# A ring of 72 image places, 65 kept rows of the transform along h, and outputs in pairs

## The chip, the cores and the metric

One core of one Trainium2 chip runs the whole kernel. The metric is the device time of one execution in microseconds, the median of several timed runs. One more execution was taken with the hardware profiler; the rows below are from it.

## The reference, cut to what matters

The input is x, 4 x 64 images of 256 x 256 values, fp32. Batches are independent; inside a batch of 64 images everything depends on everything. All of it is fp32.

```python
x = x + layer(_gn(x))                   # _gn: statistics over w-groups of 8, all images, all h
# inside layer, for the 64 images of a batch:
xa_n = _inorm(xa)                       # each image by its own mean and variance
k, q = _spec_conv(xa_n, kw), _spec_conv(xa_n, qw)     # 8 + 8 rows of modes along h, 8 along w
v = _spec_conv(xa_n, vw)
dprod = softmax(einsum(q, k) * sqrt(64 * 64))         # 64 x 64, image by image
att = _inorm(einsum(dprod, v)) + xa
att_n = _inorm(att)
mix = _spec_conv(att_n, mix_w)          # 32 + 32 rows along h, 32 modes along w
mixed = _inorm(mix + skip_w * att_n)
out = _inorm(mixed) + att
# _spec_conv: rfft2, keep the low modes, multiply, irfft2
```

An output image is therefore its input image, scaled by a factor for each group of 8 columns, plus the inverse transform of 64 x 32 modes.

## The kernel before

**Data.** Images lie in SBUF as X, 128 partitions by 64 places of 512 values (two rows of h a partition). Y holds the transform along h of all images: for each half of w (c) and for cosine and sine (k) 64 values an image, 256 values in all. The 64 rows u and -u are kept apart though their cosines are equal and their sines differ in sign. Parts of Y that are free at a time also hold S (modes after mixing, L157), powers, scratch of the attention and, as AHEAD, the first eight images of the next batch.

**Stages of a batch.** `forward` (L381, PE) transforms two images along h: eight matmuls with the image as weights and the table FWD (128 columns) streamed; ScalarE copies the result to Y (`keep_y`, L599) and squares the images (`square`), DVE sums the squares. An fp32 matmul shows as two instructions on PE, so an image has eight. `attend` (L483 for PE, L984 for DVE) is the part in which nothing is loaded or stored but the images ahead: statistics, low modes, attention, coefficients, and between their steps the transform along w of all modes (`raw_modes` L402, four groups of 16 images, then `turn_modes` L413, powers, weighing and sums). `warm` are matmuls whose result nobody reads. `produce` (L548, L727, L1202) then goes in steps of four images (u = 0 to 15, a quad): `inverse_h` (L426) for the next step, ScalarE's `keep_t`, `inverse_w` (L441) for two pairs of images, and DVE's `finish` (L1190), which adds the transform from PSUM to the scaled image in X. GpSimd scales the images before that (`scale_x`, L864), one by one; DVE does two of them itself (3 and 7), in the last batch twelve (every fourth from 19). The factors are made by `alphas` (L857, GpSimd) and `add_one` (L652, ScalarE) for eight images at a time; `place` is the order in which C2 has them.

**Overlap of batches.** From step LAG = 3 on, a step also runs `forward` for four images of the next batch, twelve behind the outputs, and three more steps at the end (u = 16 to 18) hold only that. The energies and coefficients of the second part of the images (`energy`, `deviations`, `coefficients`, `spread`, `turn_low`) are worked in from step LAG on too, from step 1 in the last batch. GpSimd waits for them before image 4 x LAG + 12 = 24. The order of each engine is written out by hand, with semaphores.

**Transfers.** All are issued by SyncE, in order. For pair q of images: store it; then (`reload`, L325) wait for the store of pair q - 1 and load the next batch's pair q - 1 into the place. The first eight images of the next batch are loaded in `attend` to AHEAD for the forward transform, and loaded a second time to X, after all others. Pairs 0, 30 and 31 (HALVED) go image by image.

**PSUM.** psY (2 banks) takes the forward transform, psT (2) the inverse along h, psP (3) and psB the outputs of four images. `inverse_w(b, s)` waits until pair s - 2 is out of its banks.

## Time and profile before

| what | value |
|---|---|
| median of 3 timed runs | 622.58 us (621.89 to 622.78) |
| span of the profiled execution | 622.2 us, 0.4 under the median; its own time outside the span is not listed |
| busy: PE, DVE, ScalarE, GpSimd | 580, 485, 363, 329 us |
| moved by DMA | 142.55 MB, 229 GB/s over the span |
| granted TensorE clock, mean | 0.992 |

The span falls into a first load with the forward transform of the first batch (to about 61 us), then for each batch `attend` (some 37 us, next to no transfers) and `produce` (some 112 us with the next batch's forward transform, 66 us in the last batch without). Matmuls are pipelined: a mean of 278 ns is the latency of one, while one starts every 107 ns; so lengths of PE are best read from start to start. A wait is shown with the engine that released it.

### The profile page before, as it was taken

What the parts mean: (1) busy time and instruction counts of PE and PEld (TensorE: products, weight loads), DVE (VectorE), ACT (ScalarE), POOL (GpSimd) and SP (SyncE); (2) the same over time, 40 slices, a digit from 0 to 9 for tenths busy, and PEclk for the clock granted to TensorE, in tenths of its full rate; (3) what the DMA queues carried; (4) which work ended last, traced back from release to release, by engine and by line L of the source; (5) the groups of instructions that cost most, each with busy time, mean ns of one, the idle gap of its engine ahead of it and who ended that gap; (6) DMA issues with size and microseconds to landing.
All of it is one profiled execution on the core that took longest, in us unless ns stands there. A gap on an engine that the chain in (4) does not pass through costs nothing. (4 is left out here: it accounts for less than half of the span.)

```text
span 622.2 us, 13914 instructions
## 1 busy us (share of the span) xinstructions
PE 580.2 (93%) x5104; PEld 476.8 (77%) x5104; DVE 484.8 (78%) x1101; ACT 362.9 (58%) x792; POOL 329.0 (53%) x392
## 2 busy tenths in 40 slices
PE   8999998999999899799999989899999998976995
PEld 8999645899899854699989964579999985454774
DVE  4666787987776779788777768897877767879897
ACT  6888554665666634566666645457576663543431
POOL 0170036959960003995975002596997100379994
PEclk9999999999999999999999999999999999998998
DMA  8993003998899810789899960279999983004788
GB/s 304 323 386 145 1 1 89 330 311 287 298 317 313 303 57 1 236 300 301 292 320 313 303 239 1 68 274 320 301 282 323 321 282 135 1 34 164 268 313 305
DMA packets 75522, 142.55 MB, mean 229 GB/s; under 512 B 6016, under 2 KB 6656, under 8 KB 75456
## 3 DMA queue, kind: packets, MB, share of 16 engines
q1 hardware_dynamic: 75456, 141.67, 67.0%
q8 instruction: 41, 0.67, 0.4%
q14 instruction: 25, 0.20, 0.1%
HBM read 74.54 MB, written 67.11 MB: 228 GB/s over the span
## 5 line engine op out<-in xcount | busy, mean ns | idle before, releaser
L870 POOL TENSOR_TENSOR X<-X,ALPHA 128x512 f32<-128x512 f32 x238 | 248.6, 1081 | 34.0 <-DVE IM L1164 20.8
L389 PE MATMUL psY<-FWD,X 128*128 128x128 f32 x1856 | 223.5, 278 | 5.8 <-DMA X<-in_x 5.7
L389 PEld LDWEIGHTS psY<-FWD,X 128*128 128x128 f32 x1856 | 212.4, 192 | 19.3 <-issue 13.2
L968 DVE TENSOR_REDUCE QP<-SQ 128x32 f32<-128x512 f32 x256 | 162.2, 679 | 50.8 <-ACT SQ L610 50.8
L932 DVE TENSOR_TENSOR X<-X,psP 128x512 f32<-128x512 f32 x192 | 125.0, 682 | 46.7 <-PE psP L451 23.9
L451 PE MATMUL psP<-INVW,T 64*128 64x256 f32 x768 | 141.1, 401 | 14.7 <-DVE X L932 11.0
L610 ACT ACTIVATE SQ<-X 128x512 f32<-128x512 f32 x232 | 132.6, 621 | 11.0 <-DVE Y L939 6.4
L848 POOL TENSOR_TENSOR Y<-Y,OMEGA 128x256 f32<-128x256 f32 x32 | 23.2, 735 | 187.2 <-ACT Y L618 187.2
L636 ACT ACTIVATE T<-psT,BIA,SCL 128x256 f32<-128x256 f32 x128 | 65.3, 560 | 95.8 <-PE psT L436 91.4
L451 PEld LDWEIGHTS psP<-INVW,T 64*128 64x128 f32 x768 | 92.3, 189 | 36.0 <-ACT T L636 16.1
L602 ACT ACTIVATE Y<-psY 128x512 f32<-128x512 f32 x128 | 76.3, 596 | 49.6 <-PE psY L389 49.0
L436 PE MATMUL psT<-INVH,Y 64*128 64x256 f32 x512 | 68.3, 384 | 3.6 <-ACT Y L624 3.6
L451 PE MATMUL psB<-INVW,T 64*128 64x256 f32 x256 | 68.6, 388 | 0.0
L436 PEld LDWEIGHTS psT<-INVH,Y 64*128 64x128 f32 x512 | 52.2, 191 | 8.8 <-ACT Y L624 4.4
L932 DVE TENSOR_TENSOR X<-X,psB 128x512 f32<-128x512 f32 x64 | 43.6, 682 | 2.7 <-POOL X L870 2.0
L451 PEld LDWEIGHTS psB<-INVW,T 64*128 64x128 f32 x256 | 45.6, 187 | 0.0
L853 POOL TENSOR_TENSOR Y<-Y 128x256 f32<-128x256 f32 x32 | 24.4, 768 | 27.5 <-DVE Y L932 27.5
L407 PE MATMUL psT<-Y,GWR 128*64 128x512 f32 x128 | 31.5, 601 | 0.0
L407 PE MATMUL psP<-Y,GWR 128*64 128x512 f32 x128 | 31.5, 602 | 0.0
L389 PEld LDWEIGHTS psY<-FWD,Y 128*128 128x128 f32 x192 | 21.9, 192 | 2.0 <-issue 2.0
L389 PE MATMUL psY<-FWD,Y 128*128 128x128 f32 x192 | 23.0, 278 | 0.0
L623 ACT ACTIVATE Y<-Y 128x128 f32<-128x128 f32 (+2 forms) x44 | 12.9, 294 | 16.3 <-POOL Y L853 8.7
(208 smaller groups left out, 553.9 us busy)
## 6 DMA issues: line engine op xcount, KB each, us to landing
X<-in_x SPq DMA_DIRECT2D x116, 512.0 KB, 5.5
out<-X SPq DMA_DIRECT2D x116, 512.0 KB, 3.9
X<-in_x SPq DMA_DIRECT2D x24, 256.0 KB, 4.6
Y<-in_x SPq DMA_DIRECT2D x6, 1024.0 KB, 5.6
out<-X SPq DMA_DIRECT2D x24, 256.0 KB, 4.5
INVH<-t_inv_h SPq DMA_DIRECT2D x1, 256.0 KB, 9.5
LW<-in_low_w SPq DMA_DIRECT2D x1, 204.0 KB, 7.1
FWD<-t_fwd SPq DMA_DIRECT2D x1, 128.0 KB, 2.0
```

Of the source, the lines that this page charges most:

```text
L389: last = mm(psY[p % 2][:, (2 * i + c) * 128:(2 * i + c + 1) * 128], image(nb, 2 * p + i)[:, a, c * 128:(c + 1) * 128], FWD[:, a, :], start ...
L407: last = mm(psR[m % 2][64 * t:64 * t + 64, :], GWR[:, c, k, :, :].rearrange("p r v -> p (r v)"), Y[:, c, k, 16 * m + 8 * t:16 * m + 8 * t ...
L436: last = mm(psT[h][:, 0:H], S[rows, q, part, :, :].rearrange("p j n -> p (j n)"), INVH[rows, part, :], start=part == 0, stop=part == 1)
L451: last = mm(out_bank(b, 2 * s + i)[:, W * a:W * (a + 1)], T[rows, s % 4, 128 * a:128 * (a + 1)], INVW[rows, :], start=True, stop=True)
L602: nc.scalar.activation(Y[:, :, :, i0:i0 + 3:2, :].rearrange("p c k i u -> p i (c k) u"), psY[p % 2][:, :].rearrange("p (i n u) -> p i n u" ...
L610: nc.scalar.activation(SQ[:, n % RING, :], flat_image(nb, n), ACT.Square).then_inc(squared, 1)
L636: nc.scalar.activation(T[:, p % 4, :], psT[p % 2][:, 0:H], ACT.Identity, bias=BIA[:, p:p + 1], scale=SCL[:, p:p + 1]).then_inc(t_kept, 1)
L848: P.tensor_tensor(v, v, over(OMEGA[:, 0:1], [[0, 4], [0, 2], [1, NV]]), MUL).then_inc(powers_weighted, 1)
L853: P.tensor_tensor(S[:, 2 * g:2 * g + 2, 0, :, :].rearrange("p q j n -> p q (j n)"), w[:, 0, :].rearrange("p (q n) -> p q n", q=2), w[:, 1, ...
L870: P.tensor_tensor(v, v, al, MUL).then_inc(x_scaled, 1)
L932: return V.tensor_tensor(out, a, b, op)
L968: V.tensor_reduce(QP[:, 4 * (k % 2) + place(n) % 4, :], SQ[:, n % RING, :].rearrange("p (a g j) -> p g a j", a=HC, j=GW), AX.XY, ADD).then ...
```

## The change

- **Rows.** FWD has 65 different rows (33 cosines, 32 sines), filled up to 128 columns with zeros. Y keeps 65 values an image and half of w (SHARE). `raw_modes` makes the modes of u and of -1 - u apart, each with half the columns and with every second word of PSUM as output; the table for w gets a third part with the signs of the sines turned. U_ORDER becomes 0, -1, 1, -2, and so on, so the low rows are the first 17. The matmuls of `forward` are as they were.
- **Ring.** X has 72 places. Image n of batch b lies in place (n - 8 b) mod 72 (`slot`). The second loading of eight images and AHEAD are gone; the next batch's images 0 to 7 are loaded at the start of a batch's outputs, image n + 8 when image n has been stored. What shared room with Y has tiles of its own (POW, QT, LATE, SMALL).
- **Steps.** LAG is 2; SECOND = 3 keeps the second part's energies and coefficients where they were.
- **Pairs.** GpSimd scales and DVE adds two images in one instruction (pairs 0, 30 and 31 one by one). DVE scales pair 1 itself, in the last batch pairs 8, 12, ..., 28. ALPHA has its factors twice, once for each row of h, written by `add_one` from a product PROD; C2 is copied in the order of images.

The core of the diff (left out: names that follow from these lines, and the reordering of the small tables):

```diff
-U0 = 8
+SHARE = 2 * NV + 1
 PAIRS, QUADS, NG = IMGS // 2, IMGS // 4, IMGS // 8
 TABLES = 17
-LAG = 3
+LAG = 2
+SECOND = 3
+SPARE = 8
+SLOTS = IMGS + SPARE
 RING = 4
 QRING = 8
-AHEAD = 8
+POWERS = 5
 HALVED = (0, PAIRS - 2, PAIRS - 1)
 SPLIT = 5
 WARM = (2, 3, 5)
+OWN_FIRST, OWN_LAST = (1,), (8, 12, 16, 20, 24, 28)
...
-U_ORDER = np.concatenate([np.arange(-8, 9), np.arange(9, 32), np.arange(-32, -8)])
+U_ORDER = np.stack([np.arange(NV), -1 - np.arange(NV)], 1).reshape(-1)
...
-    fwd = np.zeros((128, HC, 2, NU))
+    fwd = np.zeros((128, HC, 128))
     for a in range(HC):
         h = 2 * p + a
-        fwd[:, a, 0], fwd[:, a, 1] = np.cos(ang(h, u)), np.sin(ang(h, u))
-
-    gw = np.zeros((128, WC, 2, 2, NV))
+        fwd[:, a, 0:NV + 1] = np.cos(ang(h, np.arange(NV + 1)))
+        fwd[:, a, NV + 1:SHARE] = np.sin(ang(h, np.arange(1, NV + 1)))
...
+        gw[:, c, 2, 0], gw[:, c, 2, 1] = si, co
...
-        X = sb("X", [128, IMGS, HC, W])
-        Y = sb("Y", [128, WC, 2, IMGS, NU])
+        X = sb("X", [128, SLOTS, HC, W])
+        Y = sb("Y", [128, WC, IMGS, SHARE])
+        POW = sb("POW", [128, POWERS, 4, NU])
+        QT = sb("QT", [128, 8, IMGS])
+        LATE = sb("LATE", [IMGS, 6 * LOW + IMGS])
+        SMALL = sb("SMALL", [128, 224])
...
-        ALPHA = sb("ALPHA", [128, 2, 8, GROUPS])
+        PROD = sb("PROD", [128, 8, GROUPS])
+        ALPHA = sb("ALPHA", [128, 2, 8, HC, GROUPS])
...
-        S = Y[:, 0, 0, :, :].rearrange("p (q t j) n -> p q t j n", t=2, j=2)
+        Yf = [Y[:, c, :, :].rearrange("p i u -> p (i u)") for c in range(WC)]
+        S = Yf[0][:, 0:IMGS * NU].rearrange("p (q t j n) -> p q t j n", t=2, j=2, n=NU)
...
+        psO = [ctx.enter_context(nc.psum_tensor(f"psO{i}", [128, 2, 512], F32)) for i in range(2)]
+        psP = [psO[0][:, 0, :], psO[0][:, 1, :], psO[1][:, 0, :]]
+        psB = psO[1][:, 1, :]
...
-            return i % 4 == 3 and (i >= 16 if b == B - 1 else i < 8)
+            return i // 2 in (OWN_LAST if b == B - 1 else OWN_FIRST)
...
-            return LAG if b < B - 1 else 1
+            return SECOND if b < B - 1 else 1
...
+        def slot(b, n):
+            return (n - SPARE * b) % SLOTS
+
+        def image(b, n):
+            return X[:, slot(b, n), :, :]
+
+        def flat_images(b, n, size):
+            return Xf[:, slot(b, n):slot(b, n) + size, :]
...
-                if q in HALVED:
-                    sp.wait_ge(store_first[q], 16 * nb)
-                    load_images(nb, 2 * q, 2 * q + 1, load_first[q])
-                    sp.wait_ge(store_done[q], 16 * nb)
-                    load_images(nb, 2 * q + 1, 2 * q + 2, load_done[q])
+                before, times = (q - SPARE // 2, nb) if q >= SPARE // 2 else (q - SPARE // 2 + PAIRS, nb - 1)
+                if times:
+                    if before in HALVED:
+                        sp.wait_ge(store_first[before], 16 * times)
+                    sp.wait_ge(store_done[before], 16 * times)
                 else:
-                    sp.wait_ge(store_done[q], 16 * nb)
-                    load_images(nb, 2 * q, 2 * q + 2, load_done[q])
+                    sp.wait_ge(y_kept, 32 * (nb - 1) + q + 1)
+                    sp.wait_ge(squared, 64 * (nb - 1) + 2 * q + 2)
+                load(nb, q)
...
-                    sp.wait_ge(products, 8 * b + 5)
-                    sp.dma_start(AHEADf[0], x_v[b + 1, :, 0:4, :]).then_inc(ahead_in[0], 16)
-                    sp.wait_ge(energy_part, 10 * b + 8)
-                    sp.dma_start(AHEADf[1], x_v[b + 1, :, 4:8, :]).then_inc(ahead_in[1], 16)
+                    for q in range(SPARE // 2):
+                        reload(b + 1, q)
                 for q in range(PAIRS):
                     store(b, q)
-                    if more and q > AHEAD // 2:
-                        reload(b + 1, q - 1)
-                if more:
-                    reload(b + 1, PAIRS - 1)
-                    for q in range(AHEAD // 2):
-                        reload(b + 1, q)
+                    if more and 0 < q <= PAIRS - SPARE // 2:
+                        reload(b + 1, SPARE // 2 + q - 1)
...
-                    c, k = step // 2, step % 2
-                    for t in range(2):
-                        last = mm(psR[m % 2][64 * t:64 * t + 64, :], GWR[:, c, k, :, :].rearrange("p r v -> p (r v)"),
-                                  Y[:, c, k, 16 * m + 8 * t:16 * m + 8 * t + 8, :],
-                                  start=step == 0, stop=step == 3)
+                    c, k = ((0, 0), (0, 1), (1, 1), (1, 0))[step]
+                    for sign in range(2):
+                        u0, u1 = ((0, NV), (1, NV + 1)) [sign] if k == 0 else ((NV + 1, 2 * NV), (NV + 1, SHARE))[sign]
+                        first = sign + 2 * (k == 1 and sign == 0)
+                        for t in range(2):
+                            i0 = 16 * m + 8 * t
+                            last = mm(psR[m % 2][64 * t:64 * t + 64, :].rearrange("p (i n) -> p i n", n=NU)[:, :, first::2],
+                                      GWR[:, c, k + (k and sign), :, :].rearrange("p r v -> p (r v)"),
+                                      Y[:, c, i0:i0 + 8, u0:u1], start=step == 0 and sign == 0, stop=step == 3 and sign == 1)
...
-                nc.scalar.activation(Y[:, :, :, i0:i0 + 3:2, :].rearrange("p c k i u -> p i (c k) u"),
-                                     psY[p % 2][:, :].rearrange("p (i n u) -> p i n u", i=2, u=NU), ACT.Copy)\
+                nc.scalar.activation(Y[:, :, i0:i0 + 3:2, :].rearrange("p c i u -> p i c u"),
+                                     psY[p % 2][:, :].rearrange("p (i c u) -> p i c u", i=2, c=WC)[:, :, :, 0:SHARE], ACT.Copy)\
...
+                if g >= POWERS:
+                    act.wait_ge(energy_part, 10 * b + g - POWERS + 1)
...
-                al = ALPHA[:, g % 2, :, :].rearrange("p i g -> p (i g)")
-                nc.scalar.activation(al, al, ACT.Identity, bias=ONES[:, 0:1], scale=1.0).then_inc(one_added, 1)
+                nc.scalar.activation(ALPHA[:, g % 2, :, :, :], over(PROD[:, 0, 0:1], [[GROUPS, 8], [0, HC], [1, GROUPS]]),
+                                     ACT.Identity, bias=ONES[:, 0:1], scale=1.0).then_inc(one_added, 1)
...
-            def scale_x(b, i):
-
-                if b and i < AHEAD:
-                    pool.wait_ge(loaded(i), 16 * b + 16)
-                v = X[:, i, :, :].rearrange("p a (g j) -> p a g j", j=GW)
-                al = over(ALPHA[:, i // 8 % 2, place(i) % 8, 0:1], [[0, HC], [1, GROUPS], [0, GW]])
-                P.tensor_tensor(v, v, al, MUL).then_inc(x_scaled, 1)
+            def scale_x(b, i, n):
+
+                s = slot(b, i)
+                v = X[:, s:s + n, :, :].rearrange("p i a (g j) -> p (i a) g j", j=GW)
+                al = over(ALPHA[:, i // 8 % 2, i % 8, 0, 0:1], [[GROUPS, n * HC], [1, GROUPS], [0, GW]])
+                P.tensor_tensor(v, v, al, MUL).then_inc(x_scaled, n)
...
-                        if i == 4 * LAG + 12 and b < B - 1:
+                        if i == 4 * SECOND + 12 and b < B - 1:
...
-                            scale_x(b, i)
+                            if i // 2 in HALVED:
+                                scale_x(b, i, 1)
+                            elif i % 2 == 0:
+                                scale_x(b, i, 2)
...
-            def finish(b, n):
-
-                v = Xf[:, n, :]
+            def finish(b, n, size):
+
+                v = flat_images(b, n, size)
                 if by_vector(b, n):
                     dve.wait_ge(vector_alpha, b + 1 + (n >= 40))
-                    xs = X[:, n, :, :].rearrange("p a (g j) -> p a g j", j=GW)
-                    step(tt(xs, xs, over(factors(n), [[0, HC], [1, GROUPS], [0, GW]]), MUL))
+                    xs = X[:, slot(b, n):slot(b, n) + 2, :, :].rearrange("p i a (g j) -> p (i a) g j", j=GW)
+                    step(tt(xs, xs, over(factors(b, n // 2), [[GROUPS, 2 * HC], [1, GROUPS], [0, GW]]), MUL))
                 else:
-                    dve.wait_ge(x_scaled, scaled_by_pool(b, n) + 1)
-                dve.wait_ge(synth_made, 64 * b + n + 1)
-                tt(v, v, out_bank(b, n)[:, :], ADD).then_inc(out_made, 1)
+                    dve.wait_ge(x_scaled, scaled_by_pool(b, n) + size)
+                dve.wait_ge(synth_made, 64 * b + n + size)
+                tt(v, v, psO[n // 2 % 2][:, n % 2:n % 2 + size, :], ADD).then_inc(out_made, size)
...
-                        for n in range(4 * u, 4 * u + 4):
-                            finish(b, n)
-                            if n % 4 == (2 if more else 1):
+                        for q in (2 * u, 2 * u + 1):
+                            if q in HALVED:
+                                finish(b, 2 * q, 1)
+                                finish(b, 2 * q + 1, 1)
+                            else:
+                                finish(b, 2 * q, 2)
+                            if q % 2 == 0:
```

## Rows read from the trace of the kernel before

**Rows 1.** Busy time of each engine, from the page: busy us (share) xinstructions.
```profile
PE 580.2 (93%) x5104; PEld 476.8 (77%) x5104; DVE 484.8 (78%) x1101; ACT 362.9 (58%) x792; POOL 329.0 (53%) x392
```

**Rows 2.** Busy time in stretches; the first line names the columns.
```profile
core 0: us, PE busy (x) PEld busy (x) DVE busy (x) ACT busy (x) POOL busy (x), PEclk, DMA share, GB/s
260.92:264.15 3.23, 3.06 (x25) 2.36 (x25) 3.15 (x6) 1.53 (x5) 3.23 (x5) 1.00 1.05 405
264.15:346.39 82.24, 82.24 (x766) 74.75 (x764) 64.90 (x116) 54.12 (x108) 59.15 (x59) 1.00 0.91 307
203.05:215.93 12.88, 11.67 (x104) 11.51 (x102) 9.70 (x16) 8.28 (x15) 0.00 (x0) 1.00 0.89 294
352.21:365.52 13.31, 11.90 (x104) 11.58 (x102) 10.06 (x17) 8.28 (x15) 0.00 (x0) 1.00 0.91 308
501.79:515.68 13.89, 12.17 (x104) 11.65 (x102) 10.29 (x17) 8.40 (x15) 0.00 (x0) 1.00 0.84 280
```

**Rows 3.** Timeline (start, length, engine, line), tail of the first batch.
```profile
206.65 7.40 SPq L312 DMA_DIRECT2D X<-in_x  x9
...
210.11 2.02 PE L389 MATMUL psY<-FWD,X 128*128 128x128 f32 x16 [1.21 <-DMA X<-in_x]
```

**Rows 4.** Groups of instructions by line and form: count, busy us, mean ns, idle before.
```profile
L870 POOL TENSOR_TENSOR X<-X,ALPHA 128x512 f32<-128x512 f32 x238 | 248.6, 1081 | 34.0 <-DVE IM L1164 20.8 <-ACT ALPHA L655 13.2
...
L932 DVE TENSOR_TENSOR X<-X,psP 128x512 f32<-128x512 f32 x192 | 125.0, 682 | 46.7 <-PE psP L451 23.9 <-PE psB L451 20.5 <-POOL X L870 2.1
...
L602 ACT ACTIVATE Y<-psY 128x512 f32<-128x512 f32 x128 | 76.3, 596 | 49.6 <-PE psY L389 49.0
...
L848 POOL TENSOR_TENSOR Y<-Y,OMEGA 128x256 f32<-128x256 f32 x32 | 23.2, 735 | 187.2 <-ACT Y L618 187.2
...
L655 ACT ACTIVATE ALPHA<-ALPHA,ONES 128x256 f32<-128x256 f32 x32 | 16.1, 504 | 7.8 <-POOL ALPHA L861 7.7
...
L618 ACT ACTIVATE Y<-psY 128x256 f32<-128x256 f32 x24 | 8.6, 376 | 1.2 <-PE psY L421 1.2
...
L475 PE MATMUL psB<-Y 64*17 64x20 f32 x256 | 5.1, 186 | 0.0
...
L932 DVE TENSOR_TENSOR T<-T,MR 64x32 f32<-64x32 f32 x16 | 2.9, 184 | 0.6
```

**Rows 5.** Timeline, DVE at the end of that tail.
```profile
215.33 1.28 DVE L968 TENSOR_REDUCE QP<-SQ 128x32 f32<-128x512 f32 x2 [0.66 <-ACT SQ L610]
...
216.60 0.37 DVE L987 TENSOR_REDUCE SUMS<-Y 128x2 f32<-128x128 f32 x1
```

**Rows 6.** Timeline, PE in the second batch's attend.
```profile
242.62 2.79 PE L407 MATMUL psP<-Y,GWR 128*64 128x512 f32 x12
245.25 0.23 PE L458 MATMUL psT<-ONES,Y 128*64 128x1 f32 x2
...
248.54 1.27 PE L475 MATMUL psB<-Y 64*17 64x20 f32 x64
```

**Rows 7.** Timeline, DVE and PE at the head of the second batch's outputs.
```profile
256.39 1.87 DVE L932 TENSOR_TENSOR X<-X,psP 128x512 f32<-128x512 f32 x3
...
259.73 0.45 PE L451 MATMUL psP<-INVW,T 64*128 64x256 f32 x1
```

**Rows 8.** Timeline, GpSimd and DVE in the last batch.
```profile
557.77 5.20 POOL L870 TENSOR_TENSOR X<-X,ALPHA 128x512 f32<-128x512 f32 x5
...
593.77 6.26 POOL L870 TENSOR_TENSOR X<-X,ALPHA 128x512 f32<-128x512 f32 x6
...
600.75 12.46 POOL L870 TENSOR_TENSOR X<-X,ALPHA 128x512 f32<-128x512 f32 x12
...
559.93 3.12 DVE L932 TENSOR_TENSOR Y<-FP,ROWS 128x64 f32<-128x64 f32 x1
```

**Rows 9.** Timeline, DVE's loop in the last batch, first and last of ten steps.
```profile
587.13 0.69 DVE L932 TENSOR_TENSOR X<-X,psP 128x512 f32<-128x512 f32 x1 [0.16 <-PE psB L451]
...
617.36 0.69 DVE L932 TENSOR_TENSOR X<-X,psP 128x512 f32<-128x512 f32 x1 [0.16 <-PE psB L451]
```

More of the change, by code:

```diff
@@ L191, in spectral_block @@
         store_first = {q: sem(f"store_first{q}") for q in HALVED}
-        ahead_in = [sem(f"ahead_in{n}") for n in range(2)]
         fwd_in = sem("fwd_in")
@@ L567, in produce @@
                             inverse_h(b, u + 1)
-                        if new and u in (LAG, LAG + 3, LAG + 4):
+                        if new and u in (second(b), second(b) + 3, second(b) + 4):
                             pe.wait_ge(y_kept, 32 * (b + 1) + 2 * (u - LAG) + 2)
@@ L646, in vector_alphas @@
                     act.wait_ge(powers, 8 * b + 8)
-                for i in ((19, 23, 27, 31, 35, 39), (43, 47, 51, 55, 59, 63))[part] if b == B - 1 else (3, 7):
-                    last = nc.scalar.activation(over(factors(i), [[1, GROUPS]]), MR[:, 5, :], ACT.Identity,
-                                                bias=ONES[:, 0:1], scale=C2[:, place(i):place(i) + 1])
+                for q in OWN_LAST[3 * part:3 * part + 3] if b == B - 1 else OWN_FIRST:
+                    for i in range(2):
+                        c2 = C2[:, 2 * q + i:2 * q + i + 1]
+                        last = nc.scalar.activation(over(factors(b, q, i), [[GROUPS, HC], [1, GROUPS]]),
+                                                    over(MR[:, 5, 0:1], [[0, HC], [1, GROUPS]]), ACT.Identity,
+                                                    bias=ONES[:, 0:1], scale=c2)
                 last.then_inc(vector_alpha, 1)
@@ L837, in low_tables @@
                         w = LW[:, n, r, :]
[L838 removed]
+                        setup(P.tensor_tensor(w3[:, 0:1], w[:, 0:1], w[:, 0:1], op))
+                        setup(P.tensor_tensor(w3[:, 1:LU].rearrange("p (u s) -> p u s", s=2), ups(w), back(w), op))
                         if n == 1:
@@ L1250, in low @@
         w1, w2 = np.asarray(w1)[0, 0], np.asarray(w2)[0, 0]
-        rows = np.concatenate([w2, w1, np.zeros((1,) + w1.shape[1:], w1.dtype)])
+        rows = np.concatenate([w2, w1, np.zeros((1,) + w1.shape[1:], w1.dtype)])[U_ORDER[:LU] + 8]
         return rows.transpose(2, 0, 1).reshape(-1)
```

101 lines of the change are left out of this document (45 added, 56 removed).

## Prediction, made before the changed kernel ran

> **What bounds the kernel now.** I read the busy shares first: TensorE (PE) is busy for 580.2 of 622.2 us, VectorE for 484.8, the others for 363 and 329 [rows 1]. A share over the whole span mixes stages, so the second view is the busy time in stretches, cut where the second batch changes its stage [rows 2]. In the twelve steps of four images that carry a forward transform (264.15 to 346.39) PE is busy for 82.24 of 82.24 us with 766 instructions: 107.4 ns each, 6.85 us a step, at a granted clock of 1.00. No other engine, and no transfer, ends a wait of PE there. Work taken off ScalarE, VectorE (DVE) or GpSimd (POOL) in this stretch buys nothing. PE has slack in four places only: the forward-only tail of a batch (the three rows that start at 203.05, 352.21 and 501.79), the first steps after `attend` (up to 264.15), the chain inside `attend`, and the last batch. The change must earn its time in these.
>
> The third view is the timeline of the tail [rows 3]. After the last output of a batch SyncE issues its last nine loads in one stretch of 7.40 us, since each goes into the place that a store has just left, and PE waits 1.21 us for such an image. The tail has 104 instructions, which at 107.4 ns are 11.17 us. It takes 12.88, 13.31 and 13.89 us [rows 2]: 1.71 + 2.14 + 2.72 = 6.57 us are stalls of three tails.
>
> **The change part by part.** Durations are those of the profiled execution, whose span is 622.2 us; the three timed runs have a median of 622.58, 0.4 more. The sum is of differences, so I take it from the median.
>
> 1. *Ring of 72 places.* The load of image n of the next batch now goes into the place of image n - 8 of this one, and the first eight images lie in free places. A step then needs images whose places were stored four steps earlier where it was three (with LAG = 2). The last loads are issued after pair 28 is stored, three pairs ahead of the end. The 6.3 MB that were loaded twice (2.1 MB a batch, 142.55 against 136.3 MB) fell into `attend`, where nothing else moves: worth nothing. The tail stalls go: **-6.6** (bounds -6.6 and -3.3, if half of them was the queue and not the order). What is late next there is PE itself. Traffic of a full step stays at 2.1 MB in 6.85 us; the row shows 307 GB/s, and 405 GB/s in the step before it [rows 2], so the transfers have room.
>
> 2. *LAG 3 to 2.* One step without and one with only the forward part become one with both: 3.23 us (the stretch from 260.92 [rows 2]) and 34 x 107.4 ns = 3.65 us make 6.88, and the joint step takes 6.85. So the overlap by itself gives **-0.1** for three batches: PE was full in both parts. SECOND stays at 3, so energies and coefficients of part two keep their step, and the wait that holds GpSimd back for them (image 24) too. `forward` now waits for `mode_weighted` one step earlier; DVE does that product in step 0, before its first output at 256.39 [rows 7], and the forward part starts after 260.92. Cost 0; without that cover PE would wait for the 0.6 us of the product.
>
> 3. *65 rows.* The forward matmuls still stream 128 columns (the table is filled with zeros): 0 on PE. `keep_y` moves 260 values in place of 512: 596 ns become those of a 256-wide copy from PSUM, 376 [rows 4]. Of 128 such copies only the last ones of a batch lie on the path: the squares behind them, DVE's last sums and its first reduction [rows 5] start 0.22 us earlier: **-0.2 x 4**. The scaling of the table for w grows from 128 to 192 values, 64 more at 1.04 ns or less (the price of point 5), twice on the chain of `attend`: **+0.1 x 4**.
> In `raw_modes` each product of 512 columns becomes two of 256 with a stride of two words in PSUM and runs of 32 words in Y. Two blocks of 12 lie on the path of `attend`, 5.3 us (2.63 from 242.62 to the next instruction, the other is alike) [rows 6]; the rest hides beside DVE's chain. Streaming is unchanged, 24 x 107 ns for 12 x 213 ns. What the short runs and stride add no row shows directly. Lower bound: nothing. Upper bound: the nearest strided PSUM writes, those of `turn_low`, 64 instructions of 20 columns with a stride of 12 to 20 words [rows 4], are issued within 1.27 us [rows 6], so 20 ns each for 17 ns of streaming; that leaves at most some 15%, 0.8 us. I take 0.3 of it: **+0.3 x 4**.
>
> 4. *Factors doubled.* `add_one` writes 512 values in place of 256. Its row has 504 ns for 256; a copy of 512 in place of 256 costs 220 more (596 against 376) [rows 4]. It stands on ScalarE's queue ahead of `low_piece(0)`, for which the first inverse matmul waits, and GpSimd's first scaling waits for it too: **+0.2 x 4**. The reordered copy of C2 is as long as before.
>
> 5. *Outputs two by two.* DVE: 682 ns for 512 values and 184 for 32 [rows 4] give 1.04 ns a value, so a pair is 1.21 us, 1.15 from start to start, against 2 x 0.61. The sum of a pair can only begin when both are made. In steps with a forward part DVE has slack: 0. At the head DVE must multiply and add the pair (2, 3) where it did so for image 3 alone: 2.4 us against 1.9, so the third pair of inverse matmuls, which starts once image 3 is out, moves from 259.73 by **+0.4 x 3**.
> GpSimd: six images took 6.26 us [rows 8], 1.04 each. The price of a pair has no row. Not above 2 x 1.04 = 2.08, unless 1024 values lose something; the row of 256 values (735 ns, against 1081 for 512 [rows 4]) would make it 1.77. The nearest row is the same operation at 512, so I take 2.0. GpSimd fills no wait in the middle batches. In the last batch eight images cost it 6 scalings and one `alphas`, 6.98 us from 593.77 to 600.75 [rows 8], a little more than DVE's own loop below; it starts ahead and ends its last image at 613.2, so that loop sets the end. At 2.0 a pair it ends no later.
> That loop in the last batch is PE's second pair, image 3's sum, its product and sum: 3.36 us a step, from 587.13 to 617.36 in nine steps [rows 9]. With pairs I walk it through again: pair s may be made 0.14 us after pair s - 2 is summed, and takes PE 1.0 to 1.2 us; a pair of DVE's own costs 1.25 + 1.15. Eight images then take 6.7 us against 2 x 3.36 = 6.72: nothing gained, since the product of two images delays PE's next pair by 0.7 us and this comes back two pairs later. What is gained are shorter DVE sums before step 6 (eleven pairs by 0.08 us: 0.9) and image 3, which no longer waits behind the weighing. I take **-1.0**, with bounds -5 (a cheap pair on GpSimd and PE at 3.0 us a step) and +4 (the waits of the next paragraph).
> The page *GPSIMD Engine Reference* of the Trainium skill, section 3.1 (Elementwise), gives 4497 ns for a tensor_tensor of 2048 fp32 values with 156 ns of dispatch. By that an estimate for 1024 is 2.3 us, and 1.24 for 512; the row of this case has 1.08 for 512, so here the row goes ahead of the page.
>
> Sum: -6.6 - 0.1 - 0.8 + 0.4 + 1.2 + 0.8 + 1.2 - 1.0 = -4.9 us. Forecast: 622.6 - 4.9 = **617.7 us**.
>
> **Rivals.**
> - *A, strided products.* If PE writes every second word of PSUM, or reads runs of 32, at half rate, 5.3 us of path become 10.6 in each `attend`: +5.0 x 4 on top of the sum, 638 us. It decides from 1.5 us per `attend`, that is a product 30% slower. For it: no row has a stride of two. Against it: `turn_low` [rows 4, 6]. Slower than before.
> - *B, GpSimd's longer operations hold DVE.* One DVE product of two SBUF operands took 3.12 us beside GpSimd's scalings [rows 8], for 64 values, where a quiet one of 32 has 0.18 [rows 4]; PE's energy sum and what is queued behind it waited for this. GpSimd's operations become twice as long. If such a wait is a number of operations, the halving of the energies and the three products of `coefficients` in the last batch take some 6 us more, and GpSimd at 2.3 us a pair adds as much: 624 to 628 us. Against it: in the trace the wait (559.93 to 563.05) ends with GpSimd's run of scalings (557.77 to 562.97) [rows 8], and the run stays as long. The same page, section 8 (Key points), says that GpSimd shares its SBUF interfaces with VectorE; the long row agrees.
> - *C, the last batch gets fast.* A pair on GpSimd at 1.77 us, a halving that gets in between two operations, and PE at 3.0 us a step: 4 to 5 us more, 612 to 613.
> - *D, the stalls stay.* The tail waits for transfers as such: DMA share 0.84 to 0.91 in the three tails [rows 2]. Then the change does not do what it says for time: 622.6 to 624 if all stay, 621.5 if a few do. Against it: 294 GB/s is less than what other stretches reach, and the wait comes with the last store.
>
> **How the numbers follow.** Forecast and its neighbourhood (613.5 to 621.3) 0.52, C 0.14, D and small costs that eat the gain 0.16, A 0.10, B 0.08. A measurement of this kernel can tell about 0.2%, 1.2 us, from no change. Faster 0.52 + 0.14 = 0.66, same 0.16, slower 0.18. The range takes in C with the low bound of the last batch and D with small costs, and leaves out A, half of B and the far end of C: 610 to 624.
>
> **What would show it.** The tail (8 images now) at 68 or so instructions in 7.4 us with no wait for a transfer; the joint steps at 107.4 ns an instruction still, so 6.85 us; `keep_y` at 0.38 us; a block of 24 products in `attend` at 2.6 to 2.9 us (A: 5); DVE's pair 1.21 us, GpSimd's 2.0; the last batch's eight images in 6.7 us, and a gain of at most 2 us from its first inverse matmul to the end. `attend` 0.4 us longer each. The forecast is wrong if PE's joint steps have waits, if the products cost over 1.2 us more per `attend`, or if the last batch moves by over 3 us.

## The result and the profile of the changed kernel

| | before | changed |
|---|---|---|
| device time, median of 16 runs | 622.43 us (620.57 to 625.9) | 619.73 us (618.74 to 622.12) |
| ratio | | 0.995 [0.9936, 0.9965] |
| profiled execution | span 622.2 us | span 617.3 us, its own time 619.44 |
| moved by DMA | 142.55 MB | 136.34 MB |

The change is worth 0.5%, some 3 us; the forecast was 4.9. The page of the changed kernel begins:

```profile
PE 578.8 (94%) x5360; PEld 497.1 (81%) x5360; DVE 475.4 (77%) x976; ACT 344.3 (56%) x792; POOL 314.9 (51%) x291
```

It answers to [rows 1]: PE has 256 instructions more (the products in halves) and yet is busy for 1.4 us less; the other three have less work, and in the stages that PE bounds this shows nowhere.

Where did the 3 us come from? I cut each kernel's timeline at the same events: a batch's `attend` begins with the first `warm` matmul behind the last sum of squares and ends with the first `inverse_w`; `produce` ends where the next `attend` begins, in the last batch with DVE's last sum; the drain is from there to the end of the span. "Before, again" is a second profile of the kernel before, taken with the experiments.

| us | to the first attend | attend, four batches | produce, three joint batches | last batch | drain |
|---|---|---|---|---|---|
| before | 67.60 | 36.80 36.70 37.06 37.19 | 112.57 112.52 112.96 | 65.97 | 2.8 |
| before, again | 66.70 | 36.76 37.43 36.83 36.73 | 113.04 111.64 113.10 | 65.21 | 2.9 |
| changed | 66.59 | 37.30 37.21 37.22 37.22 | 110.97 110.90 110.90 | 65.25 | 3.7 |

Against the mean of the two profiles of before: joint batches -5.2, attend +1.2, last batch -0.3, drain +0.9, in sum -3.4, and 0.2 more outside the span (2.1 us, 1.9 before); the part ahead of the first attend differs by 0.9 between the two profiles of before. Their last batches differ by 0.76, so the -0.3 there says little. The timed medians say -2.7, their ratio -3.1.

The gain is in the tail. SyncE and PE there in the changed kernel, timelines of the first batch:

```profile
201.58 1.04 SPq L316 DMA_DIRECT2D X<-in_x  x2
202.67 5.80 SPq L320 DMA_DIRECT2D out<-X  x5
208.52 2.76 SPq L316 DMA_DIRECT2D X<-in_x  x5
```

```profile
206.32 3.84 PE L388 MATMUL psY<-FWD,X 128*128 128x128 f32 x32
210.00 0.28 PE L399 MATMUL psT<-ONES,QP 128*128 128x1 f32 x2
210.14 3.82 PE L388 MATMUL psY<-FWD,X 128*128 128x128 f32 x32
213.80 0.28 PE L399 MATMUL psT<-ONES,QP 128*128 128x1 f32 x2
```

These answer to [rows 3]. No line of PE carries a wait, where before one had 1.21 us for an image. The two loads at 201.58 bring the last pair that this tail transforms, and they are issued ahead of the last five stores. The five loads behind the stores are not for this tail: this tail transforms the second batch, and they bring images 0 to 7 of the third, into places from which those stores come. So for the third and fourth batch these eight images are loaded in the tail before the `attend` ahead of their use, and not beside the first outputs behind it, as the description of the ring has it. The same in stretches (tail, attend and produce of the second batch, then the end of the span); the columns are those of [rows 2]:

```profile
206.32:213.88 7.56, 7.56 (x70) 7.56 (x68) 7.20 (x13) 4.53 (x9) 0.00 (x0) 1.00 0.89 290
214.86:252.16 37.30, 34.06 (x351) 23.39 (x350) 30.49 (x119) 15.82 (x48) 11.65 (x16) 1.00 0.05 20
252.16:363.06 110.90, 110.05 (x991) 99.91 (x992) 85.40 (x124) 68.84 (x148) 65.35 (x43) 0.98 0.89 300
611.00:613.00 2.00, 1.14 (x9) 0.74 (x8) 1.92 (x4) 0.00 (x0) 0.00 (x0) 1.00 1.02 379
613.00:615.00 2.00, 0.00 (x0) 0.00 (x0) 0.56 (x1) 0.00 (x0) 0.00 (x0) 0.83 1.01 378
```

The tail is 7.56 of 7.56 us busy, with the DMA engines at 0.89 as before. In the last two rows the transfers are at their limit (share 1.02 and 1.01), 378 GB/s, while DVE is nearly done: the end is a queue of stores.

The groups that answer to [rows 4], and the block of products that answers to [rows 6]:

```profile
L881 POOL TENSOR_TENSOR X<-X,ALPHA 128x1024 f32<-128x1024 f32 x107 | 208.4, 1977 | 49.2 <-DVE IM L1178 33.7 <-ACT ALPHA L662 15.5
...
L946 DVE TENSOR_TENSOR X<-X,psO 128x1024 f32<-128x1024 f32 x116 | 140.7, 1220 | 56.9 <-PE psO L454 53.8 <-POOL X L881 2.0
...
L605 ACT ACTIVATE Y<-psY 128x260 f32<-128x260 f32 x128 | 49.8, 389 | 65.8 <-PE psY L388 65.5
...
L662 ACT ACTIVATE ALPHA<-PROD,ONES 128x512 f32<-128x512 f32 x32 | 23.0, 717 | 7.9 <-POOL PROD L873 7.9
```

```profile
240.73 2.88 PE L410 MATMUL psO<-Y,GWR 128*64 128x248 f32 x24
243.44 0.22 PE L461 MATMUL psT<-ONES,SMALL 128*64 128x1 f32 x2
```

From start to start the block takes 2.71 us, 2.63 before: a stride of two in PSUM and runs of 32 words cost at most 0.08. And DVE's loop in the last batch, which answers to [rows 9], with what it does to PE:

```profile
594.88 2.35 DVE L946 TENSOR_TENSOR X<-X,psO 128x1024 f32<-128x1024 f32 x2
597.52 1.22 DVE L946 TENSOR_TENSOR X<-X,psO 128x1024 f32<-128x1024 f32 x1 [0.29 <-PE psO L454]
599.25 1.22 DVE L946 TENSOR_TENSOR X<-X,psO 128x1024 f32<-128x1024 f32 x1 [0.51 <-PE psO L454]
600.39 1.22 DVE L946 TENSOR_TENSOR X<-X,psY 128x1024 f32<-128x1024 f32 x1
601.69 2.35 DVE L946 TENSOR_TENSOR X<-X,psO 128x1024 f32<-128x1024 f32 x2
```

```profile
609.88 2.27 PE L454 MATMUL psO<-INVW,T 64*128 64x256 f32 x16 [1.30 <-DVE X L946]
```

Eight images in 601.69 - 594.88 = 6.81 us. The row with psY is the product of DVE's own pair (its factors lie in that bank); PE waits until it and its sum are through.

### The profile page after: what moved, and what is told of

It is laid out like the page before. It is cut to its first block and busy times, and to the rows that moved or that the text cites. A ratio compares the mean times of both kernels' runs of the same rounds, so it can differ in the third digit from the quotient of the medians.

```text
span 617.3 us, 14108 instructions
## 1 busy us (share of the span) xinstructions
PE 578.8 (94%) x5360; PEld 497.1 (81%) x5360; DVE 475.4 (77%) x976; ACT 344.3 (56%) x792; POOL 314.9 (51%) x291
## 2 busy tenths in 40 slices
DMA packets 72354, 136.34 MB, mean 221 GB/s; under 512 B 5920, under 2 KB 6560, under 8 KB 72288
## 5 line engine op out<-in xcount | busy, mean ns | idle before, releaser
L881 POOL TENSOR_TENSOR X<-X,ALPHA 128x1024 f32<-128x1024 f32 (+1 forms) x131 | 233.3, 1812 | 49.2 <-DVE IM L1178 33.7
L388 PE MATMUL psY<-FWD,X 128*128 128x128 f32 x2048 | 246.1, 279 | 0.0
L946 DVE TENSOR_TENSOR X<-X,psO 128x1024 f32<-128x1024 f32 (+1 forms) x140 | 155.7, 1128 | 64.5 <-PE psO L454 61.4
L454 PE MATMUL psO<-INVW,T 64*128 64x256 f32 x1024 | 142.5, 400 | 18.6 <-DVE X L946 15.0
L454 PEld LDWEIGHTS psO<-INVW,T 64*128 64x128 f32 x1024 | 97.2, 191 | 35.1 <-issue 13.7
L860 POOL TENSOR_TENSOR POW<-POW,OMEGA 128x256 f32<-128x256 f32 x32 | 23.2, 737 | 168.8 <-ACT POW L623 168.8
L605 ACT ACTIVATE Y<-psY 128x260 f32<-128x260 f32 x128 | 49.8, 389 | 65.8 <-PE psY L388 65.5
L410 PE MATMUL psT<-Y,GWR 128*64 128x256 f32 (+1 forms) x256 | 32.5, 388 | 0.0
L410 PE MATMUL psO<-Y,GWR 128*64 128x256 f32 (+1 forms) x256 | 32.4, 389 | 0.0
L662 ACT ACTIVATE ALPHA<-PROD,ONES 128x512 f32<-128x512 f32 x32 | 23.0, 717 | 7.9 <-POOL PROD L873 7.9
```

What stands on the lines that cost most here:

```text
L388: last = mm(psY[p % 2][:, (2 * i + c) * 128:(2 * i + c + 1) * 128], image(nb, 2 * p + i)[:, a, c * 128:(c + 1) * 128], FWD[:, a, :], start ...
L410: last = mm(psR[m % 2][64 * t:64 * t + 64, :].rearrange("p (i n) -> p i n", n=NU)[:, :, first::2], GWR[:, c, k + (k and sign), :, :].rearr ...
L454: last = mm(out_bank(b, 2 * s + i)[:, W * a:W * (a + 1)], T[rows, s % 4, 128 * a:128 * (a + 1)], INVW[rows, :], start=True, stop=True)
L605: nc.scalar.activation(Y[:, :, i0:i0 + 3:2, :].rearrange("p c i u -> p i c u"), psY[p % 2][:, :].rearrange("p (i c u) -> p i c u", i=2, c= ...
L860: P.tensor_tensor(v, v, over(OMEGA[:, 0:1], [[0, 4], [0, 2], [1, NV]]), MUL).then_inc(powers_weighted, 1)
L881: P.tensor_tensor(v, v, al, MUL).then_inc(x_scaled, n)
```

## The experiments

Two theories stood against each other. Mine: loads that wait for stores just issued made the tail wait, so the ring's places are the whole gain, and the smaller parts nearly cancel. The rival: the depth of the overlap (LAG) or the pairs carry a share, or the kernel before merely varies. A further question was why the last batch gave next to nothing, and what else bounds a batch's head.

**The kernel before, once more** (no edit).

> The kernel before, unchanged, profiled once more. In the two profiles at hand the span fell from 622.2 to 617.3 us (4.9), while the timed medians fell by 2.7 only. Theory (the profile of before was a long one): the changed kernel's time is its span plus 2.1 us (619.44 against 617.3), so a span of 622.2 belongs to a time of 624.3, 1.9 above the median of 622.4. Then this profile shows a span of 620 to 621 for a time near 622.4, and the stalls of the three tails and of the first load, which end with a transfer, are shorter than the 6.57 us and 1 us seen. Rival (the gain was given back outside the span): the span is 622 again for a time of 622.4, and the two kernels differ in what lies around it.

Measured: 623.22 us, ratio 0.999 [0.9974, 1.0006]. Its profile has a span of 620.3 us and a time of its own of 622.2. So a span is 1.9 us short of the device time, and the span of 622.2 on which the prediction rests belongs to a run of about 624.1, 1.6 over the median. Its tails wait for transfers again, at other places: PE in the first tail, timeline:

```profile
206.63 2.02 PE L389 MATMUL psY<-FWD,X 128*128 128x128 f32 x16 [0.57 <-ACT Y L602]
209.64 2.02 PE L389 MATMUL psY<-FWD,X 128*128 128x128 f32 x16 [0.98 <-DMA X<-in_x]
...
214.17 2.02 PE L389 MATMUL psY<-FWD,X 128*128 128x128 f32 x16 [0.49 <-DMA X<-in_x]
```

The first of these waits is for a transfer as well, though it is put down to ScalarE: the copy that PE needs there had ended long before, while the load of the pair, issued at 199.82, landed at 206.50. From the last `inverse_w` to the last forward matmul the three tails take 12.80, 13.24, 13.82 in one profile and 14.00, 12.14, 13.47 in the other; the changed kernel has 7.56, 7.56, 7.57. A single tail differs by up to 1.2 us between the two profiles, but their sums only by 0.25. I had expected shorter stalls in the profile that is nearer the median, and this did not come: the longer profile lost its time ahead of the first `attend` (0.9) and in the last batch (0.76).

**LAG back to 3, ring kept.**

```diff
-LAG = 2
+LAG = 3
```

> The changed kernel with LAG = 3 instead of 2: only the overlap is undone, the ring of 72 places and its early loads stay. Theory (prediction, point 2: the overlap is worth 0.1 us): the tails are three forward-only steps of 3.65 us, 11.2 us, without a stall, and the time is that of the changed kernel within 0.5 us, 619.5 to 620.5. Rival (LAG earned the gain): 2 to 5 us slower than the changed kernel, 622 to 625.

Measured: 620.68 us, 0.9954 [0.9937, 0.9971] against before, the changed kernel being at 0.995. Joint batches 110.94, 110.87, 110.87: the same to 0.03. The tail of 104 instructions, in stretches:

```profile
204.13:215.69 11.56, 11.55 (x104) 11.46 (x102) 9.97 (x17) 7.47 (x16) 0.00 (x0) 1.00 0.96 338
```

The same 104 matmul instructions took 12.88 to 13.89 us in [rows 2]; here they have no stall, with *more* traffic (338 against 280 to 308 GB/s). The depth of the overlap is worth nothing that these runs can tell, and the transfers had room.

**LAG 3, and each load behind the store of the pair that was just issued**, as before, though the places are free much earlier.

```diff
-LAG = 2
+LAG = 3
...
-                    if more and 0 < q <= PAIRS - SPARE // 2:
-                        reload(b + 1, SPARE // 2 + q - 1)
+                    if more and q > SPARE // 2:
+                        reload(b + 1, q - 1)
+                if more:
+                    reload(b + 1, PAIRS - 1)
```

> As the run with LAG = 3, and the loads are issued as in the kernel before: the next batch's pair q - 1 after the store of pair q, though its place has been free for four pairs. Theory (the stall of the tail comes from the order of loads behind stores): the tails stall again by 1.5 to 2.7 us each, 3 to 6 us in all against the run with LAG = 3 and early loads, 623 to 626. Rival (the stall came with something else, as the waits on stores that had just been issued, which are gone here too): below 621.

Measured: 622.14 us, 0.9984 [0.9969, 0.9998]: 1.46 above the kernel with LAG 3 on the same chip. Joint batches 111.76, 111.41, 110.88, the mean 0.46 above 110.89. PE in its first tail:

```profile
207.29 2.03 PE L390 MATMUL psY<-FWD,X 128*128 128x128 f32 x16
209.87 2.02 PE L390 MATMUL psY<-FWD,X 128*128 128x128 f32 x16 [0.55 <-ACT Y L607]
211.73 0.28 PE L401 MATMUL psT<-ONES,QP 128*128 128x1 f32 x2
```

The wait is put down to a copy of ScalarE, but the one that PE needs had ended by 207.73. What came last is the load of the pair: issued at 204.48 and landed at 209.73, 0.14 us before PE goes on. The second tail waits 0.30 us for a load, the third not at all. So the late order by itself makes PE wait for transfers, by less than expected: 622.14 lies below the theory's 623 to 626 and above the rival's 621.

What does the kernel before have beside the late order? SyncE's waits, over the whole span, in the kernel before, in this run (where no load waits for a store), and in the changed kernel:

```profile
SPq L312 <- DMA out<-X: 75.9, 69, 2.6
```

```profile
SPq L316 <- ACT Y L607: 1.0, 1, 1.0
```

```profile
SPq L316 <- DMA out<-X: 144.0, 80, 4.4
```

In the kernel before a load stands until the store of its own place has landed. The load for which PE waits 1.21 us [rows 3] is that of images 58 and 59; it is not one of the nine loads behind it, but was issued at 204.74, 0.02 us after the store of its place landed, and landed itself at 209.97. In the five other tails of the two profiles the load of this pair is issued 0.01 to 0.02 us after such a landing too. The changed kernel's loads wait for stores even longer in sum (144.0 us), but each is issued four pairs earlier than there, and no wait of PE in the joint batches comes of it. It is the lead that counts, not the waiting.

Two profiles of before have a mean of 112.64, so of 1.75 us a batch the order of issue carries 0.46. The rest, 1.3, I put down to the waits for stores, by the landings above. No run shows this by itself: the kernel before also differs from this one in the second loading, the wider `keep_y` and the single images. By the medians the order carries 1.46 of about 3 us, so how the gain splits is uncertain.

**Images one by one, all else as changed.**

```diff
-                            if i // 2 in HALVED:
-                                scale_x(b, i, 1)
-                            elif i % 2 == 0:
-                                scale_x(b, i, 2)
+                            scale_x(b, i, 1)
...
-                            if q in HALVED:
-                                finish(b, 2 * q, 1)
-                                finish(b, 2 * q + 1, 1)
-                            else:
-                                finish(b, 2 * q, 2)
+                            finish(b, 2 * q, 1)
+                            finish(b, 2 * q + 1, 1)
```

DVE's own product is made for one image at a time as well.

> The changed kernel with GpSimd's scalings and DVE's products and sums one image at a time, as before (128 x 512); DVE's own images stay pairs 1 and 8, 12, ..., 28, so two of its images now follow each other. Theory (prediction, point 5: pairs are worth about 1 us in the last batch and cost up to 0.4 us at the head of each other batch): last batch 0.5 to 2 us longer than the 65.25 us of the changed kernel, the three others 0 to 0.4 us shorter each, time 619.5 to 621. Rival (a pair on GpSimd at 1.94 us is what made the last batch possible): GpSimd then needs 7.0 us for eight images again and sets the end, 3 us or more slower, over 622.5.

Measured: 620.96 us, 0.996 [0.9946, 0.9973]. Joint batches 111.17, 111.10, 111.10; last batch 64.89; drain 3.7. So the pairs gain 0.2 us in a joint batch, where the prediction had them cost 0.4. The 0.5 to 2 us that single images were expected to cost the last batch did not come. It is 0.36 shorter with them, but that is not shown to be due to the pairs: the two runs with LAG 3 have the pairs too and took 64.86 and 64.84 us there. The pairs are not what made the drain longer either.

**`low_piece(0)` ahead of `add_one(0)` on ScalarE in `attend`.** Both kernels have `add_one` first; it had become 0.2 us longer, and the question was what stands behind it.

```diff
-                add_one(b, 0)
                 low_piece(b, 0)
+                add_one(b, 0)
```

> The changed kernel with one pair of ScalarE instructions exchanged at the end of attend: low_piece(0), for which the first inverse matmul waits, ahead of add_one(0), which now waits for GpSimd and writes 512 values. In the changed kernel low_piece(0) starts 0.6 to 1.0 us after its data are there. Theory (what the doubled factors cost lies on PE's start only, and the head is bound by DVE's weigh_modes(7) behind GpSimd's weighing): attend up to the first output matmul is 0.8 to 1.1 us shorter (36.2 against 37.2), and that is given back before the first outputs; time within 0.7 us of the changed kernel, 618.8 to 620. Rival (it is on the path): 3 to 4 us faster, 616.

Measured: 619.31 us, 0.9925 [0.9905, 0.9945]. `attend` falls from 37.2 to 36.12, 36.03, 36.05, 36.03, by 1.2 us each, more than the 0.72 of `add_one`, as its wait of 0.75 for GpSimd's product is off the path too. But the joint batches take 112.60, 111.55, 112.50 against 110.9: what was won is given back, at the very head. DVE at the head of the second batch:

```profile
254.58 0.42 DVE L996 TENSOR_REDUCE FP<-POW 128x4 f32<-128x256 f32 x1 [2.48 <-POOL POW L860]
254.91 0.68 DVE L946 TENSOR_TENSOR Y<-psY,MIX 128x512 f32<-128x512 f32 x1
255.51 1.27 DVE L946 TENSOR_TENSOR X<-X,psO 128x512 f32<-128x512 f32 x2
```

PE delivered the first image earlier (its `inverse_w` starts at 252.09, 36.03 after the start of `attend`), but DVE stands 2.48 us in a fold of powers that GpSimd hasn't weighed yet, behind its first two scalings. The first sum of images is queued behind it. PE then waits 1.98 us for DVE, where the changed kernel's PE waits 1.32 at this place in its first and third batch; the 0.66 between them are the 0.65 by which the second joint batch is longer. The first and third lose 1 us more, and there TensorE's granted clock fell behind the wait: it is 0.72 in the six microseconds behind it (from 108.30 and from 404.50), and 1.00 behind that of the second (from 256.90). The intervals of the two ratios overlap, so no gain in time is shown.

**That queue undone**, on top of the previous edit: ScalarE makes the powers of group 7 (SPLIT + 2) right behind those of group 6, DVE does its product `weigh_modes(7)` before the fold that waits, and the fold (`fold_powers(6)`) comes after the first pair of images.

```diff
                 mode_powers(b, SPLIT + 1)
+                mode_powers(b, SPLIT + 2)
...
                 weigh_modes(b, SPLIT + 1)
-                fold_powers(b, SPLIT + 1)
+                weigh_modes(b, SPLIT + 2)
...
                                 finish(b, 2 * q, 1)
                                 finish(b, 2 * q + 1, 1)
+                            if q == 0:
+                                fold_powers(b, SPLIT + 1)
```

(The two lines at u == 0 that did this are taken out.)

> As low_first, and DVE no longer waits for GpSimd ahead of the first outputs: mode_powers(7) of ScalarE and weigh_modes(7) of DVE come straight after number 6, and fold_powers(6), which waits for GpSimd's weighing, comes after the first pair of outputs. Theory (DVE's queue bounds the head): the first output sum starts 1.0 to 1.5 us earlier against the start of attend, in all four batches; the three joint ones keep it since PE is full behind, the last is bound by GpSimd and keeps less: 3 to 4 us faster than the changed kernel, 615.5 to 617. Rival (GpSimd's first scalings bound the head): less than 1 us faster, over 618.7.

Measured: 612.73 us, 0.9825 [0.9804, 0.9846]. Joint batches 109.78, 109.70, 109.70, and `attend` keeps its 36.1: 2.3 us a batch. DVE at the same place:

```profile
248.83 1.29 DVE L945 TENSOR_TENSOR Y<-psY,MIX 128x512 f32<-128x512 f32 x2 [0.28 <-ACT POW L623]
250.81 1.28 DVE L945 TENSOR_TENSOR X<-X,psO 128x512 f32<-128x512 f32 x2 [0.70 <-PE psO L454]
252.01 0.41 DVE L995 TENSOR_REDUCE FP<-POW 128x4 f32<-128x256 f32 x1
```

Now DVE waits for PE, not for GpSimd. Its first sum comes 37.3 us after the start of `attend` (at 213.49); in the changed kernel 40.0 (254.84 - 214.86). The last batch gains nothing of it: 66.43 against 65.25, so `attend` and outputs together take 102.5 in both. There PE waits 3.77 and 3.81 us for DVE, behind its products of the energies and of the coefficients (1.65 and 3.80 in the changed kernel), so the earlier start ends in a longer wait. The gain is larger than expected (615.5 to 617): PE's waits for DVE at the head of a joint batch fell from 1.32 and 0.44 us to 0.47, on top of the 1.1 us of `attend`.

**GpSimd stands still during the coefficients of the last batch**, as it does in the others; the rest as changed.

```diff
-                        if i == 4 * SECOND + 12 and b < B - 1:
+                        if i == (4 * SECOND + 12 if b < B - 1 else 12):
                             pool.wait_ge(coef_made, 2 * b + 2)
```

> The changed kernel, and in the last batch GpSimd waits before image 12 until DVE has made the coefficients, as it does before image 24 in the other batches. In the changed kernel three products of DVE with SBUF operands took 2.03, 0.92 and 0.92 us there beside GpSimd's scalings, and 0.3 each where GpSimd was idle; PE stood 3.80 us behind them. Theory (rival B of the prediction is real in size, and on the path): the coefficients take 1.6 us instead of 4.7, the last batch is 2 to 3 us shorter than 65.25 us, time 616.5 to 618. Rival (the last batch is paced by GpSimd or by the loop of DVE and PE, and the wait is slack): within 1 us of the changed kernel.

Measured: 617.4 us, 0.9902 [0.988, 0.9924]. Last batch 61.93 us against 65.25. DVE in the changed kernel, where GpSimd scales all through (558.14 to 565.87):

```profile
561.95 2.03 DVE L950 TENSOR_SCALAR SMALL<-PAIR,IM 64x32 f32<-64x32 f32 x1
564.02 0.27 DVE L950 TENSOR_SCALAR IM<-IM 64x1 f32<-64x1 f32 x1
564.21 1.84 DVE L949 TENSOR_SCALAR SMALL<-PAIR,IM 64x32 f32<-64x32 f32 x2
```

with PE behind it:

```profile
567.72 3.79 PE L454 MATMUL psO<-INVW,T 64*128 64x256 f32 x16 [3.80 <-DVE X L946]
```

and with the pause:

```profile
563.13 0.28 DVE L950 TENSOR_SCALAR SMALL<-PAIR,IM 64x32 f32<-64x32 f32 x1
563.45 0.27 DVE L950 TENSOR_SCALAR IM<-IM 64x1 f32<-64x1 f32 x1
563.65 0.37 DVE L949 TENSOR_SCALAR SMALL<-PAIR,IM 64x32 f32<-64x32 f32 x2
```

The same three instructions: 2.03 + 1.84 us become 0.28 + 0.37. GpSimd stands for 1.23 us in the pause and the batch wins 3.3. The time wins 2.3 by the medians and some 3 by the ratios; in the profiled execution the second `attend` took 38.17 us, with a granted clock of 0.57 in 250:258 at its end.

**All three edits together.**

> All three edits of this call on the changed kernel. Theory: the gains lie in different stretches and add up, 5 to 7 us faster than the changed kernel, 612.5 to 614.5. Rival: the last batch is bound by GpSimd once its head is shorter, so that the pause costs there what it saves: 615.5 or more.

Measured: **610.45 us** (609.06 to 610.59), ratio 0.9783 [0.9761, 0.9804] against the kernel before, where the changed kernel has 0.995: some 1.7% less than that, and below the 612.5 to 614.5 that were expected, as the edit at the head alone had already been. `attend` 36.1, joint batches 109.78, 109.70, 109.70, last batch 63.35, drain 3.7. The page:

```profile
PE 575.7 (95%) x5360; PEld 493.5 (81%) x5360; DVE 471.4 (77%) x976; ACT 344.3 (57%) x792; POOL 314.9 (52%) x291
```

The busy shares are those of the changed kernel; 9 us went (span 608.3 against 617.3) without taking any work away.

## Why the prediction was right, and where its steps missed

The forecast was 617.7 us, the time is 619.73, inside the range and on the side that had 0.66. The mechanism, that the change takes stalls out of the tails and pays small prices elsewhere, is what the runs show. The gain was put 2 us too high. That the miss is no larger is luck in part, since prices that were put too high (`attend`, the heads) made up for gains that were put too high (tails, last batch) and for a drain that wasn't in the sum. Step by step:

- **The time of the profiled run** (right at the start of the part-by-part sum: "whose span is 622.2 us; the three timed runs have a median of 622.58, 0.4 more"). This compared a span with device times. The second profile of before has 1.9 us between them, so the execution read was about 1.6 us longer than the median. By the second profile that excess lay outside the tails.
- **Tails, -6.6.** The mis-sized gain. The reading of [rows 3] took the image that PE waited for as one of the last nine loads; it was the one ahead of them. And the unstalled tail was put at 11.17 us (104 x 107.4 ns); with LAG 3 and the ring it measures 11.36 from the last `inverse_w` to the last forward matmul. By that floor, the stalls are 5.8 us in the profile read and 5.5 in the other. What reached the batches is 112.64 - 110.92 = 1.72 a batch, -5.2 in all, head and last copies included, for which the sum had -6.6 - 0.1 - 0.6 + 1.2 = -6.1. What was said to be late next, PE itself, is.
- **LAG, -0.1.** Right: 0.03 us a batch in the other direction. The product that `forward` now needs earlier shows no cost.
- **65 rows.** `keep_y` takes 389 ns (376 forecast). The products of a block cost 0.08 us more, not the 0.15 that I had put on each of two. Rival A, half rate, is refuted by that row. The scaling of the table for w takes 313 ns in place of 278, twice an `attend`: +0.07 where +0.1 was put.
- **Factors doubled, +0.2 an attend.** 717 ns against 504, +0.21: right. `attend` as measured is 0.3 us longer each, where products, factors and the table's scaling had +0.6 in the sum: +1.2 in place of +2.4. What I didn't see is that `add_one` sat on the chain with its *wait* for GpSimd, and that DVE's queue stood ready to take back what shortening this chain gives: the experiment with `low_piece` first gave 1.2 us an `attend` and no gain in time that is clear.
- **Pairs.** DVE 1.22 us (1.21 forecast), GpSimd 1.98 (2.0); for 2 x 512 values one by one it takes 2.16. The page *GPSIMD Engine Reference* of the Trainium skill, section 3.1 (Elementwise), led to an estimate of 2.3 us; the trace doesn't agree with it for this operation. (The 156 ns of dispatch that the estimate uses stand in that table's column for VectorE; halving the 4497 ns alone gives an estimate of 2.25 us.) The sign at the joint heads was wrong: +0.4 each was -0.2. From the first `inverse_w` to the first forward matmul a head takes 10.55 us with LAG 3 and 10.47 before, +0.08 with all changes together.
- **Last batch, -1.0.** Eight images take 6.81 us against 6.7 forecast and 6.72 before. The first sums do not gain as walked through, since the coefficients stand in DVE beside GpSimd, and PE waits 3.80 us there; the kernel before has waits of 3.99 and 2.93 us around them in one profile and of 1.94 and 3.45 in the other. Measured -0.3, which is less than the two profiles of before differ, and behind it a term that wasn't in the sum: the **drain, +0.9**. The last product of DVE's own pair ends at 608.4, so the last eight images are summed from 608.51 to 613.56, in 5.05 us, 2.1 MB or 415 GB/s; stores leave at 379 and 378 GB/s in the rows above. In the kernel before the last eight took 6.8 us (612.57 to 619.37). The end was moved from DVE to the stores. This is read from the timelines; no run changed the drain alone.
- **Rival B** (longer operations of GpSimd hold DVE) was given as a loss of 6 us. The waits are there, 1.70, 2.03 and 1.84 us, and the run with the pause shows for the last two that GpSimd causes them. The kernel before had such waits too, 3.12 us the longest [rows 8]; in its second profile the same product took 1.06. Added up over the halving of the energies and the three products of `coefficients`, DVE's instructions take 5.8 us in the changed kernel, 4.4 with images one by one, and 6.8 and 4.8 in the two profiles of before, so the loss of 6 us did not come. Section 8 (Key points) of the same page of the Trainium skill says that GpSimd shares its SBUF interfaces with VectorE; the pause agrees, with 2.03 and 1.84 us becoming 0.28 and 0.37. C and D did not come: the last batch stayed, and the tail's stalls are gone.

Why, then, does so large an edit move so little? It took 5.2 us out of the joint batches, gave 1.2 back in `attend` and 0.9 in the drain, and the rest of the spared work (14 us of GpSimd, 19 of ScalarE and 9 of DVE by the page, and 6.2 MB) lay beside a PE that is full: 110.05 of 110.90 us in a joint batch.

## What to carry to other kernels

Compare a span with spans only, and read stalls on transfers from more than one execution: here a single tail varied by up to 1.2 us between two profiles, the sum of three by 0.25. Take the floor of a stage from a run without stalls, where there is one, and not from a count of instructions. When PE waits for an image, look for the issue and the landing of that image's load; the engine named beside a wait can be another. Before an engine's work is made shorter, look at what is queued on the *other* engines' in-order lists at the place where they meet: a few operations moved (`low_piece` ahead of `add_one`, powers and weighing earlier, a fold behind the first sum) gave 7 us, more than the new buffer. Where small vector operations on SBUF operands stand next to a stream of GpSimd's large ones, try a pause: here it paid.

## What the runs showed of the hardware that was not expected

- **Small DVE operations beside GpSimd.** 64 x 32 values take 0.28 us while GpSimd is idle and 2.03 while it scales pairs (1977 ns each); DVE's sums with a PSUM operand beside the same scalings stay at 1.22.
- **TensorE's clock after a wait.** In the last batch, and once after an `attend`, PE runs at a granted clock near 0.5, that is 1.2 GHz, for some microseconds near a wait. The stretches of the changed kernel, columns as above:

```profile
253.50:256.00 2.50, 2.50 (x14) 2.06 (x12) 2.09 (x4) 1.80 (x6) 2.50 (x3) 0.51 0.00 0
256.00:260.00 4.00, 3.65 (x32) 2.76 (x29) 3.62 (x5) 2.13 (x6) 3.86 (x4) 1.00 0.48 181
...
568.00:575.00 7.00, 7.00 (x43) 6.31 (x44) 5.53 (x9) 1.02 (x2) 6.86 (x5) 0.62 0.67 250
```

  Behind the wait of 3.80 us sixteen `inverse_w` take 3.79 us, against 2.00 at full clock. With the pause PE has shorter waits around the coefficients (0.67, 0.58 and 1.04 us) and the same stretch keeps 1.00:

```profile
564.00:568.00 4.00, 2.38 (x22) 1.57 (x20) 2.68 (x5) 1.02 (x2) 3.56 (x2) 1.00 0.57 216
568.00:575.00 7.00, 5.91 (x92) 5.17 (x94) 6.50 (x10) 2.43 (x5) 6.86 (x5) 1.00 0.60 225
```

  So part of the pause's 3.3 us is clock. It was not separated, but the run with LAG 3 bounds it roughly: PE waits 3.81 us at the coefficients there too, the clock is 0.79 in 569.57:576.57, the stretch that answers to the 0.62 above, and the last batch is 0.4 us shorter. Scaled from 0.17 to the whole 0.38 that is missing, an estimate from these two runs is 0.9 us of the 3.3.
- **Strided writes to PSUM.** Every second word, in runs of 32: 24 instructions in 2.71 us for 12 twice as long in 2.63.
